# Attention and mixture-of-experts layer on one core: the loops of all five engines written out

## The diff under test

Every loop on an engine becomes a loop of the program that writes the instructions, so that each iteration has instructions of its own. Each address and each awaited count is then a constant. The order of the work on each engine, the waits, the buffers and the transfers stay. Program text grows by that: bodies 1 to 14 stand fourteen times, on five engines. The core of the diff, which repeats on each engine:

```
-def is_static(x):
-    return isinstance(x, int)
...
-            with sp.Fori(1, BODIES - 1) as j:
+            for j in range(1, BODIES - 1):
                 body(j)
...
-            with pe.Fori(1, BODIES - 1) as j:
+            for j in range(1, BODIES - 1):
                 body(j)
...
-            with pe.Fori(2, NG - 1) as G:
+            for G in range(2, NG - 1):
                 b1_group(G)
...
-            with pe.Fori(1, NG // 2) as i:
+            for i in range(1, NG // 2):
                 ffn_group(i * 2, 0)
                 ffn_group(i * 2 + 1, 1)
...
-            with dve.Fori(1, NG) as G:
+            for G in range(1, NG):
                 b1_group(G)
...
-            with dve.Fori(2, NG // 2) as i:
+            for i in range(2, NG // 2):
                 group(i * 2, 0, done=True)
                 group(i * 2 + 1, 1, done=True)
...
-            with act.Fori(1, BODIES - 1) as j:
+            for j in range(1, BODIES - 1):
                 body(j)
...
-            with pool.Fori(3, NB * PAIRS) as n:
+            for n in range(3, NB * PAIRS):
                 pair(n)
...
-            with pool.Fori(0, 2 * NG) as G:
+            for G in range(0, 2 * NG):
                 pool.wait_ge(mv_done, G + 1)
```

More of the change, by code:

```diff
@@ L318, in body @@
                         for h in range(2):
-                            if h and not (is_static(j) and j == 0 and t == 0):
+                            if h and not (j == 0 and t == 0):
                                 sp.wait_ge(e_full, base + entry(t, 0, last))
@@ L330, in body @@
                             maxima(((t + 1) % 4) // 2, (t + 1) % 2)
-                    if is_static(j) and j == 0:
+                    if j == 0:
                         load_later(t)
             body(0)
-            with sp.Fori(1, BODIES - 1) as j:
+            for j in range(1, BODIES - 1):
                 body(j)
@@ L427, in body @@
                         at = entry(t, s, last)
-                        begin = is_static(j) and j == 0 and t == 0
+                        begin = j == 0 and t == 0
                         if s == 0:
@@ L532, in x1_tr @@
             def x1_tr(G):
-                if not (is_static(G) and G == 0):
+                if not (G == 0):
                     pe.wait_ge(x1t_r, G)
@@ L551, in b1_group @@
             def b1_group(G, last=False):
-                begin = is_static(G) and G == 0
+                begin = G == 0
                 pe.wait_ge(scaled, NB * NH if last else ((G + 1) // 2 + 1) * NH)
@@ L571, in b1_group @@
                     b1_proj(u)
-                if not (is_static(G) and G < 2):
+                if not (G < 2):
                     router(G - 2)
@@ L707, in body @@
                         if u == 4:
-                            copy_out(g, t % 2, 0, is_static(j) and g < 2)
+                            copy_out(g, t % 2, 0, g < 2)
                 if last:
@@ L713, in _ @@
             body(0)
-            with dve.Fori(1, BODIES - 1) as j:
+            for j in range(1, BODIES - 1):
                 body(j)
@@ L839, in group @@
                     if not first:
-                        down(G - 1, c, 1 - gp, is_static(G) and G < 3)
+                        down(G - 1, c, 1 - gp, G < 3)
                     if done and c == 1:
@@ L942, in body @@
                         at = entry(t, s, last)
-                        if not (is_static(j) and j == 0 and t == 0 and s < PBUF):
+                        if not (j == 0 and t == 0 and s < PBUF):
                             act.wait_ge(pv_done, e - PBUF + 1)
@@ L954, in body @@
                                 act.wait_ge(bcol_done, n + 1)
-                            if kind == "v" and half == 0 and not (is_static(j) and j == 0 and t < 2):
+                            if kind == "v" and half == 0 and not (j == 0 and t < 2):
                                 act.wait_ge(pv_done, (g - 1) * 16)
@@ L980, in b1_group @@
                     act.wait_ge(tr_full, G * GT + u + 1)
-                    if not (is_static(G) and G == 0 and u < 2):
+                    if not (G == 0 and u < 2):
                         act.wait_ge(y_full, G * GT + u - 1)
                     act.activation(attn_tr[:, u % 2, :], ring[:, u % 2, :], ACT.Copy).then_inc(tr_done, 1)
-                    if u == 2 and not (is_static(G) and G < 2):
+                    if u == 2 and not (G < 2):
                         x1t_evac(G - 2)
@@ L988, in _ @@
             b1_group(1)
-            with act.Fori(2, NG) as G:
+            for G in range(2, NG):
                 b1_group(G)
@@ L1009, in _ @@
             group(1)
-            with act.Fori(1, NG // 2) as i:
+            for i in range(1, NG // 2):
                 group(i * 2)
@@ L1056, in pair @@
             def pair(n):
-                if not is_static(n):
+                if n > 2:
                     scale(n * 2 - 5, 1)
```

## The program it belongs to

```
x : [4, 1024, 128]                      # 4 sequences, 32 tiles of 128 tokens
q, k, v = x Wq + bq, x Wk + bk, x Wv + bv        # 16 heads of 64
q, k = rope(q), rope(k)
out = softmax(q k' / 8) v                        # per sequence and head
x = layernorm(x + out Wo + bo)
shared = (silu(x W1) * (x W2)) W3                # hidden size 512
gates = top 2 of 8 of sigmoid(x Wr), chosen with a bias
routed = sum over experts of gate * (silu(x A_e) * (x B_e)) C_e
x = layernorm(x + shared + routed)
```

## The kernel as it stood

| | |
|---|---|
| median of 3 runs | 965.85 us (965.68 to 966.56) |
| profiled execution | 965.88 us; span in the trace 964.0 us, 1.9 us lie around it |
| granted TensorE clock, mean | 0.993 of full speed |
| PE / DVE / ACT / POOL busy | 94 / 89 / 76 / 51% of the span |
| attention, bodies 0 to 15 | 34.5 to 708.1 us |
| projection and first norm | 710 to 761 us |
| feed-forward and second norm | 764 to 964 us |

### Profiler output for the unedited kernel

One profiled execution on the slowest core, in us unless ns is written; L12 is line 12 of the kernel. 1 busy time (PEld: TensorE's weight loads), 2 busy tenths in 40 slices (PEclk: granted clock), 3 DMA queues, 4 the chain that ended last, 5 costly groups with the idle time before them and its releaser, 6 DMA issues.

```text
span 964.0 us, 27784 instructions
## 1 busy us (share of the span) xinstructions
PE 904.6 (94%) x8425; PEld 578.4 (60%) x8425; DVE 859.0 (89%) x1423; ACT 735.7 (76%) x1415; POOL 489.6 (51%) x321
## 2 busy tenths in 40 slices
PE   3999999999999999999999999999989799999895
PEld 0355555555555555555555555555567668998785
DVE  5999999999999999999999999999836599999797
ACT  2599999999999999999999999999976533333230
POOL 2677666767776676777667767766242100000001
PEclk9999999999999999999999999999999899999998
DMA  5332221221112122111221211122000000000000
GB/s 152 102 106 62 57 55 44 55 55 44 44 46 63 45 48 61 44 44 44 57 53 44 66 44 44 44 54 56 8 29 1 1 1 12 13 11 12 12 12 23
DMA packets 21561, 42.47 MB, mean 44 GB/s; under 512 B 7443, under 2 KB 11539, under 8 KB 21395
## 3 DMA queue, kind: packets, MB, share of 16 engines
q1 hardware_dynamic: 21522, 42.01, 17.9%
HBM read 6.08 MB, written 2.10 MB: 8 GB/s over the span
## 4 chain that ended last, share of the span: by engine, by line
PE 59%; DVE 22%; issue 10%; ACT 7%; DMA 1%; POOL 1%; DVEq 1%; SPq 0%; ACTq 0%; POOLq 0%
DVE nmax L678 17%; PE ring L353 14%; PE pE L433 14%; PE pO L381 8%; ACT prob L946 6%; PE pE L606 4%; PE ring L606 4%; PE pE L619 3%; PE ring L619 3%; PE pO L619 3%; PE pE L361 2%; PE ring L508 2%; PE pE L367 1%; PE pE L515 1%; DVE arena L791 1%
## 5 line engine op out<-in xcount | busy, mean ns | idle before, releaser
L678 DVE TENSOR_REDUCE nmax<-ring 128x1 bf16<-128x1024 f32 x512 | 596.8, 1213 | 14.6 <-PE ring L353 14.6
L946 ACT ACTIVATE prob<-pE 128x512 bf16<-128x512 f32 x1024 | 550.3, 613 | 36.4 <-PE pE L433 29.1
L433 PE MATMUL pE<-qk_aug 128*128 128x512 bf16 x1024 | 372.0, 382 | 6.0
L353 PE MATMUL ring<-qk_aug 128*128 128x512 bf16 x1024 | 310.0, 385 | 18.6 <-DMA qk_aug<-qk_rope 8.6
L381 PEld LDWEIGHTS pO<-vt,prob 128*128 128x128 bf16 x4096 | 215.8, 98 | 115.9 <-ACT prob L946 0.6
L381 PE MATMUL pO<-vt,prob 128*128 128x65 bf16 x4096 | 249.7, 193 | 0.4 <-ACT prob L946 0.4
L1022 POOL TENSOR_TENSOR arena<-o_sum,recip 128x512 f32 (+1 forms) x64 | 66.9, 1045 | 187.6 <-DVE recip L690 187.6
L1036 POOL TENSOR_TENSOR qk_swap<-qk_swap,sin 128x1024 bf16<-128x1024 bf16 x62 | 130.3, 2124 | 34.7 <-DMA qk_swap<-qk_raw 34.7
L353 PEld LDWEIGHTS ring<-qk_aug 128*128 128x128 bf16 x1024 | 91.2, 97 | 93.9 <-DVE nmax L678 45.6
L1030 POOL TENSOR_TENSOR qk_cos<-qk_raw,cos 128x1024 bf16<-128x1024 bf16 x62 | 130.3, 2122 | 17.1 <-DVE qk_rope L673 13.9
L1046 POOL TENSOR_TENSOR qk_rope<-qk_cos,qk_swap 128x1024 bf16<-128x1024 bf16 x62 | 130.4, 2126 | 0.0
(11 more groups left out here) (107 smaller groups left out, 871.5 us busy)
## 6 DMA issues: line engine op xcount, KB each, us to landing
qk_swap<-qk_raw SPq DMA_DIRECT2D x64, 256.0 KB, 3.6
qk_aug<-qk_rope SPq DMA_DIRECT2D x128, 128.0 KB, 2.3
out_dram<-arena SPq DMA_DIRECT2D x8, 256.0 KB, 2.3
raw_w<-in_w_upT SPq DMA_DIRECT2D x4, 384.0 KB, 3.8
qk_aug<-nmax_t SPq DMA_DIRECT2D x64, 2.0 KB
xtok<-in_xtok SPq DMA_DIRECT2D x1, 1024.0 KB
qk_aug<-qk_aug SPq DMA_DIRECT2D x62, 2.0 KB, 1.9
xT<-in_xT SPq DMA_DIRECT2D x1, 768.0 KB, 6.3
```

What stands on the lines that cost most here:

```text
L353: mm = pe.matmul(ring[:, r, half * 512:half * 512 + 512], q_aug[:, par, h, q * P:q * P + P], k_aug[:, par, h, half * 512:half * 512 + 512] ...
L433: pe.matmul(pE[:, at % SLOTS, :], k_aug[:, par, h, kt * P:kt * P + P], q_aug[:, par, h, qh * HALF:qh * HALF + HALF], start=True, stop=True ...
L678: dve.tensor_reduce(nmax[:, hp, q:q + 1], ring[:, r, :], AX.X, ALU.max, negate=True).then_inc(max_done, 1)
L946: act.activation(prob[:, s % PBUF, :], pE[:, at % SLOTS, :], ACT.Exp, scale=SCALE).then_inc(e_done, 1)
```

## Expected

Attention was taken as paced by DVE, ACT and PE together, the projection by late PE, feed-forward by PE except where DVE's loop goes round. Forecast: 965.88 + 0 - 6.4 - 3.9 = 955.6 us, range 949 to 963.

## Measured

The edit saved 1.5% of the run time.

The kernel with its loops written out takes 952.39 us (median; 951.24 to 952.44) against 966.2 us for the kernel before beside it: a ratio of 0.985 [0.9833, 0.9867]. The profiled execution took 952.44 us, 13.4 less than the profiled one of before, at the same mean clock of 0.993. The prediction was 955.6 us with a range of 949 to 963; the time lies in it, 3.2 us under the forecast.

What follows compares the result with a forecast made beforehand.

Steps and rivals of the forecast that it cites:

- -3.9 us: Feed-forward: the 2.78 and 1.14 us excess of groups 5 and 6, where DVE's loop goes round, disappears; at least -2.0.
- The step: Projection: time between fourth projections of successive groups falls from 6.47 to 5.4 us, -6.4 us over six steps.
- the lower bound of 5.2: Projection: shortest step allowed, if DVE's register steps are worth 0.3 us; -7.6 us in all.
- the allowance for the registers left beside PE's: Projection: DVE's register work still held in the two sample steps of 5.53 and 5.63 us, up to 0.3 us.
- the other step, 5.53: Projection: group 0 to 1, PE and ACT written out, 6.30 us less 0.77 for DVE's one-time splitting of router weights.
- 0 was said: Attention: bodies stay at 42.43 us in the mean, no change over fourteen bodies, range -6.0 to +3.8 us.
- PE's register work: Attention: 0.28 us between heads 0 and 2 plus 0.14 between heads 1 and 3, 0.42 us a body expected to go.
- rival B: Attention: exponential handoffs slower by 0.06 us lie on the path, 16 a body, +13.4 us, total 969.0; chance 0.08.
- the argument against rival B: Attention: head 3 has the slower handoffs in body 0 yet takes 9.97 against 9.95 us, so most are made up.
- Streaming code isn't free, because body 1 took 0.47 us more: Attention: body 1, moving four 16 KB instruction packets, took 42.89 against 42.42 us; reason for choosing 0 above the middle, 42.35.
- rival A: Attention: streamed code is free, body 1's 0.47 us a first-pass effect; -6.0 us, bodies 42.0, total 949.6; chance 0.20.
- the lower end: Attention: heads 0 and 2 at 11.06 us, heads 1 and 3 at 9.94, a body of 42.00; -6.0 us.

Runs made afterwards that it cites:

- experiment 2: Kernel before with only PE's projection loop and DVE's feed-forward loop written out; 957.37 us.
- Experiment 7: Changed kernel with the attention loop put back on PE alone; 960.15 us.
- 9: Changed kernel with PE's attention loop put back and ACT waiting for PE's product first at exponentials and at copies; 954.06 us.
- 11: Changed kernel with the maxima row ahead of every swap but the last, and ACT waiting for the product first at copies and exponentials; 944.47 us.
- experiment 3: Changed kernel with ACT's two waits at the exponential exchanged, score block first, freed buffer second; 953.05 us.
- experiment 1: Changed kernel with the loops of attention bodies 1 to 14 put back on all five engines; 953.54 us.
- experiment 4: Changed kernel with the 2 KB row of maxima sent ahead of the swap of q and k halves on SP; 950.71 us.
- experiment 5: Changed kernel with the row of maxima ahead of every swap but the last, which keeps its place; 950.13 us.
- experiment 6: Changed kernel with the row of maxima ahead of every swap but the last, plus 40 waits added at the start of ACT's program; 952.1 us.
- experiment 10: Changed kernel with the row of maxima ahead of every swap but the last, and ACT waiting for the product first at copies only; 946.73 us.

## Review

### Why the prediction was right or wrong

**Feed-forward: right but for 0.26 us.** -3.9 us was said, as the most that could come, and -4.06 came. The mechanism is shown by experiment 2, where DVE's loop alone was written out in that stage, for 3.80 us. The other 0.26 came with the stage's other loops, whose registers were said to cost nothing. The Trainium skill, "Runtime: NRT & Kernel Launch", section "Instruction fetch mechanics", says that a taken branch to code outside the two pages at hand makes the engine wait for a fetch; DVE's 2.72 and 1.61 us, gone with the loop, agree, and in the kernel before 8 KB packets of instructions start at 895.9 and 898.3 us, in the first gap and 0.3 us ahead of the second.

**Projection: the right mechanism, mis-sized.** The step was put at 5.4 us; it is 5.18, just under the lower bound of 5.2. The term that failed is the allowance for the registers left beside PE's, which the prediction called DVE's: 5.63 with the others looped was read correctly (experiment 2 gives 5.63 in every step), 0.23 was taken off, and 0.3 off the other step, 5.53, gave the bound of 5.2. With DVE, ACT and POOL written out it is 0.45. Six steps gave -7.7 instead of -6.4, and the stretches around them another 0.5. That is 1.8 of the 3.2 us.

**Attention: a sum near zero, for other reasons than those given.** 0 was said and -1.5 us came over the fourteen bodies, inside the bounds (-6.0 to +3.8); the whole stage gave -1.1. Point by point:

- PE's register work was put at 0.42 us a body by comparing heads. Experiments 7 and 9 against the changed kernel and 11 give 0.54 and 0.49. That step held, a little undersized, and it is PE's alone.
- The exponential's handoff became 0.06 us slower, and it is hidden, as the argument against rival B said (experiment 3). But that was only half of the step: the copies have the same handoff, were not in the prediction at all, and are on the path with 0.17 us a body. And with the copies cured, the exponentials are worth 0.14 us (42.01 to 41.87). So rival B's mechanism is there, covered by a neighbour, and its price is 0.14 us a body, not 0.96.
- "Streaming code isn't free, because body 1 took 0.47 us more" was the wrong reading of body 1. Written out, body 1 takes 42.19 us and moves the same four packets; looped again it takes 42.89 (experiment 1). The 0.47 us belong to the loop's first pass, as rival A said. What streaming does cost is elsewhere: the row of maxima had 0.23 us of slack, and packets of instructions moving in the same heads go with landings of 3.5 to 4.17 us (1.4 us over the attention, gone in experiment 4); and ACT stops at four places in its code, of which two make a body longer (about 0.25 us each, experiments 5 and 6). Of the 28 rows behind a swap in bodies 1 to 14 of the changed kernel, the seven with a small packet started 1.3 to 2.5 us after their issue landed at 3.28 to 3.63 us, body 10's, with a large one started as it was issued, at 4.17, and the other 20 at 3.19 to 3.23. Experiment 7, without the large packets, had body 10's row on time and the other four still late. That the small packets delay the row is argued from their standing side by side; that the row's place behind the swap makes it matter is shown.
- Rival A's body of 42.0 us was not reached, 42.18 was. It would have come with the copies' order kept (42.01, experiment 10), and the lower end is not an end: 41.87.

In experiment 5 twelve of the fourteen bodies lie within 0.03 us of one another, though each streams its own code, and bodies 5 and 12 are 0.2 to 0.28 us longer. The Trainium skill, same page and section, says that crossing a boundary is mostly hidden: the twelve agree, the two don't. It also says that code comes in blocks of 16 KiB, 256 instructions. PE's packets here are of 16 KB, but ACT's are of 8 KB and come every 128 of its instructions, and its stops lie multiples of 128 apart (experiment 6); the measurement decides.

So the forecast of "no change" in attention was a balance of -0.5 us from PE, +0.3 from the handoffs and +0.16 from late rows and ACT's stops, of which it had named the first, priced the second at the wrong instruction, and looked for the third in the wrong place.

### What to carry to other kernels

Before writing out a loop, find the engine whose register instructions are late and write out that one: here PE in the projection and in attention, and DVE in the feed-forward. DVE, ACT and POOL share another 0.45 us a step in the projection. Afterwards look again at each handoff that became the bound: where an instruction has two waits with constant counts, put the one that comes last in time first in the program, so that the instruction itself carries it, at every instruction of that handoff at once, since they cover for each other. And give small transfers that the next stage waits for a place ahead of the large ones on their queue.

### What the runs showed that I had not expected

- The order of two waits in ACT's program is worth 0.06 us of a handoff (0.475 against 0.415), and with registers in the counts the same order gave the faster one. The records show which instruction carries which wait: with constants the exponential carries the one that stands first in the program, with registers the product's, which stands last.
- In ACT's program two changes that are worth 0.02 and 0.17 us alone are worth 0.31 together.
- A 2 KB transfer behind two of 256 KB landed 3.2 us after its issue, ahead of them 1.72 to 1.75. With 0.23 us of slack, a landing 0.95 us later made a head of 11.17 us one of 11.92.
- 40 waits for one count, written one after the other, became 20 instructions of ACT. Each took 0.077 us once the count was reached, 1.5 us in all (experiment 6).
- ACT's stops at the edges of its blocks of code cost time where the edge lay between the wait for a product and the instruction that used it. Changing which of the two carries the wait covered them, without moving the code.
